# Second layer's square terms added by GpSimd, and the one-hots in a different step

### What does this kernel compute?

```python
x = layernorm(x + L0(x)); x = layernorm(x + L1(x)); x = layernorm(x + L2(x)); x = layernorm(x + L3(x))

def L1(h):                       # 8 times
    h = h + dt * (alph * 0.5 * (adj @ h - h) + h @ w_eff - h + x0)

def L2(x, adj, adj, nv1, nv2, W, b):
    outputs = [x]
    for a in (adj, adj, softmax(relu(nv1 @ nv2))):
        x1 = x * sum(a, axis=1); outputs.append(x1)
        x1 = x1 * sum(a, axis=1); outputs.append(x1)
    return concatenate(outputs) @ W + b

def L3(H, ..., src, dst):        # gathers and scatters by src and dst: one-hot matrices in the kernel
```

### What does the change do?

GpSimd adds the two scaled squares (both). VectorE then joins in three operations of 256 columns: P0*s plus that sum, P1*t added, P2 added, each with one operand in PSUM. ScalarE's scales become s*s and t*t, which VectorE makes once (squares). The one-hot steps 0 to 2 of GpSimd stand one Euler step earlier, the first ahead of the row gather, and S1 stands last, behind mates and split3.0. TensorE's waits for the banks of the terms are for the last of the three joins.

```diff
@@ -49,12 +49,12 @@
         hlo.0.1 h1.1.1 hlo.1.0 hlo.1.1 rank.0 z2 conv.0 conv.1 y0.0 y0.1 stats.0.0 chain.0.0 conv.2 conv.3 norm.0.0
         y0.2 y0.3 stats.0.1 chain.0.1 t1.0 t1.1 alpha norm.0.1 t1.2 t1.3 init.0 init.1 init.2 init.3 t.7 g.7 t.6
         soft.0 g.6 t.5 recip.0 rank.1 soft.1 g.5 t.4 recip.1 g.4 t.3 turn g.3 t.2 g.2 t.1 picked weights g.1 login
-        t.0 last.0 stats.1.0 t2.0 t2.1 chain.1.0 last.1 stats.1.1 chain.1.1 l2.0 l2s.0 l2t.0 t2.2 t2.3 l2.1 l2s.1
-        l2t.1 stats.2.0 chain.2.0 l2.2 shift.2.0 l2s.2 l2t.2 l2.3 stats.2.1 chain.2.1 l2s.3 l2t.3 stats.2.2
+        squares t.0 last.0 stats.1.0 t2.0 t2.1 chain.1.0 last.1 stats.1.1 chain.1.1 l2.0 l2s.0 l2t.0 t2.2 t2.3 l2.1
+        l2s.1 l2t.1 stats.2.0 chain.2.0 l2.2 shift.2.0 l2s.2 l2t.2 l2.3 stats.2.1 chain.2.1 l2s.3 l2t.3 stats.2.2
         chain.2.2 norm.2.1 split3.1 norm.2.2 split3.2 split3.3 gather.0 leaky gather.1 seg expcol shares expand
         mix.0 mix.1 wout.0 wout.1 stats.3.0 chain.3.0 stats.3.1 shift.3.0 chain.3.1 norm.3.0 shift.3.1 norm.3.1""",
-    "gpsimd": """const const2 nodes w1 xt.0 const3 xt.1 wd negn w2 fc nv apad q.0 q.1 g.7 q.2 g.6 q.3 g.5 l2sum g.4 q.4 rows
-        g.3 onehot.0 g.2 onehot.1 g.1 weights onehot.2 onehot.3 s1 mates split3.0""",
+    "gpsimd": """const const2 nodes w1 xt.0 const3 xt.1 wd negn w2 fc nv apad q.0 q.1 g.7 q.2 g.6 q.3 g.5 l2sum g.4 q.4
+        onehot.0 rows g.3 onehot.1 g.2 onehot.2 g.1 weights onehot.3 both.0 both.1 both.2 both.3 mates split3.0 s1""",
 }
 
 
@@ -303,7 +303,7 @@
 
         VECTOR_LOW = 2
 
-        AWAKE = ((3, "ones", 0), (2, "loop2", NB - 1), (4, "t.0", NB - 1), (3, "t2_lo.3", 0), (1, "l2_s.3", 0),
+        AWAKE = ((3, "ones", 0), (2, "loop2", NB - 1), (4, "t.0", NB - 1), (3, "t2_lo.3", 0), (1, "l2_all.3", 0),
                  (5, "exp_col", 0), (0, "bt.0", 0), (4, "loop2", NB - 1),
                  (2, "seg", 0), (5, "seg", 2), (2, "shares_0", 0))
         QV_BANK = (6, 4)
@@ -514,13 +514,19 @@
                 ins.then_inc(pool_done, 1)
                 gp.wait_ge(pool_done, pool["nv", 0])
 
+            def both(a):
+
+                sums = l2_sums[a % 2]
+                gp.wait_ge(act_done, act[f"l2.{a}", 1])
+                G.tensor_tensor(sums[:, :, 0, :], sums[:, :, 0, :], sums[:, :, 1, :], ALU.add).then_inc(pool_done, 1)
+
             def split3(a):
                 gp.wait_ge(act_done, act[f"x3_hi.{a}", 0])
                 G.tensor_tensor(gL[0][:, a], X[:, a], raw(gH[0][:, a]), ALU.subtract).then_inc(pool_done, 1)
 
             run({"const": const, "const2": const2, "const3": const3, "wd": wd, "w1": w1, "xt": xt, "fc": fc,
                  "w2": w2, "negn": neg_n_of, "q": q, "g": g_low, "l2sum": l2sum, "apad": apad, "nv": nv_low,
-                 "weights": weights, "nodes": nodes, "rows": rows, "onehot": onehot, "s1": s1, "mates": mates_of,
+                 "weights": weights, "nodes": nodes, "rows": rows, "onehot": onehot, "both": both, "s1": s1, "mates": mates_of,
                  "split3": split3}, ORDER["gpsimd"])
 
         @block.scalar
@@ -751,9 +757,11 @@
 
                 ac.wait_ge(pe_done, pe[f"l2_squares.{a}", 0])
                 if a >= 2:
-                    ac.wait_ge(dve_done, dve[f"l2_all.{a - 2}", 0])
+                    ac.wait_ge(dve_done, dve[f"l2_row.{a - 2}", 0])
+                if a == 0:
+                    ac.wait_ge(dve_done, dve["squares", 0])
                 squares = ps[:, L2_BANK[1][a], :].rearrange("p (b j d) -> p b j d", b=GB, j=2)
-                for j, sums in enumerate((row_sum, t_sum)):
+                for j, sums in enumerate((row_sq, t_sq)):
                     copy(l2_sums[a % 2][:, :, j, :], squares[:, :, j, :], scale=sums[:, a:a + 1]).then_inc(act_done, 1)
 
             def split3(a):
@@ -1041,24 +1049,28 @@
                 dv.wait_ge(act_done, act[f"t2_hi.{a}", 0])
                 done(V.tensor_tensor(TL[:, :, block_of(a)], turned(a % 2), raw(TH[:, :, block_of(a)]), ALU.subtract))
 
+            def squares():
+
+                dv.wait_ge(act_done, act[f"row_sum.{NB - 1}", 0])
+                dv.wait_ge(act_done, act["t_sum.1", 1])
+                V.tensor_tensor(row_sq, row_sum, row_sum, ALU.mult)
+                done(V.tensor_tensor(t_sq, t_sum, t_sum, ALU.mult))
+
             def l2(a):
 
-                sums, terms = l2_sums[a % 2], l2_terms(a)
-                dv.wait_ge(act_done, act[f"l2.{a}", 1])
+                dv.wait_ge(pool_done, pool[f"l2_both.{a}", 0])
                 dv.wait_ge(pe_done, pe[f"l2.{a}", 0])
-                done(V.tensor_tensor(sums[:, :, :, :].rearrange("p b j d -> p b (j d)"), terms[:, :, 0:2 * D],
-                                     sums[:, :, :, :].rearrange("p b j d -> p b (j d)"), ALU.add))
+                done(V.scalar_tensor_tensor(F[:, a], l2_terms(a)[:, :, 0:D], row_sum[:, a:a + 1],
+                                            l2_sums[a % 2][:, :, 0, :], ALU.mult, ALU.add))
 
             def l2_s(a):
-                sums = l2_sums[a % 2]
-                dv.wait_ge(dve_done, dve[f"l2_sum.{a}", 0])
-                done(V.scalar_tensor_tensor(F[:, a], sums[:, :, 0, :], row_sum[:, a:a + 1], l2_terms(a)[:, :, 2 * D:3 * D],
+                dv.wait_ge(dve_done, dve[f"l2_row.{a}", 0])
+                done(V.scalar_tensor_tensor(F[:, a], l2_terms(a)[:, :, D:2 * D], t_sum[:, a:a + 1], F[:, a],
                                             ALU.mult, ALU.add))
 
             def l2_t(a):
-                sums = l2_sums[a % 2]
                 dv.wait_ge(dve_done, dve[f"l2_s.{a}", 0])
-                done(V.scalar_tensor_tensor(F[:, a], sums[:, :, 1, :], t_sum[:, a:a + 1], F[:, a], ALU.mult, ALU.add))
+                done(V.tensor_tensor(F[:, a], l2_terms(a)[:, :, 2 * D:3 * D], F[:, a], ALU.add))
 
             def split3(a):
                 dv.wait_ge(act_done, act[f"x3_hi.{a}", 0])
@@ -1478,7 +1490,7 @@
                 done(last)
                 if a >= 2:
 
-                    pt.wait_ge(dve_done, dve[f"l2_s.{a - 2}", 0])
+                    pt.wait_ge(dve_done, dve[f"l2_all.{a - 2}", 0])
                 for b in range(GB):
                     for i, (lhs_t, rhs) in enumerate(three(TH[:, b, block_of(a)], TL[:, b, block_of(a)],
                                                            VH[:, 0:3, :], VL[:, 0:3, :])):
@@ -1514,7 +1526,7 @@
 
 
                 pt.wait_ge(pool_done, pool[f"onehot.{NB - 1}", 0])
-                pt.wait_ge(dve_done, dve["l2_s.2", 0])
+                pt.wait_ge(dve_done, dve["l2_all.2", 0])
                 gather_parts(((False, 0), (True, 0), (False, 1)))
 
             def gather():
@@ -1531,7 +1543,7 @@
             def score0():
 
                 pt.wait_ge(act_done, act["log", 0])
-                pt.wait_ge(dve_done, dve["l2_s.3", 0])
+                pt.wait_ge(dve_done, dve["l2_all.3", 0])
                 T.matmul(ps[0:HR, 3, 0:E], ones[0:1, 0:HR], log_a[:, :], start=True, stop=False)
 
             def score():
```

More of the change, by code:

```diff
@@ L89 @@
     "shift": [("shift", 1)],
-    "t2": [("t2_lo", 1)], "l2": [("l2_sum", 1)], "l2s": [("l2_s", 1)], "l2t": [("l2_all", 1)],
+    "t2": [("t2_lo", 1)], "l2": [("l2_row", 1)], "l2s": [("l2_s", 1)], "l2t": [("l2_all", 1)], "squares": [("squares", 1)],
     "split3": [("x3_lo", 1)], "gather": [("gather_lo", 2)], "leaky": [("leaky", 2)], "seg": [("seg", 3)],
@@ L96 @@
     "fc": [("centred", 1)], "w2": [("w2_lo", 1)], "negn": [("neg_n", 1)], "q": [("q_lo", 1)],
-    "g": [("g_lo", 3)], "apad": [("a_pad", 1)], "l2sum": [("l2_sum", 1)], "nv": [("nv", 1)],
+    "g": [("g_lo", 3)], "apad": [("a_pad", 1)], "l2sum": [("l2_sum", 1)], "both": [("l2_both", 1)], "nv": [("nv", 1)],
     "weights": [("v_lo", 1), ("w_lo", 1)], "nodes": [("nodes", 1)], "onehot": [("onehot", 1)], "s1": [("s1", 1)], "mates": [("mates", 1)],
@@ L245, in build_program @@
         r, r_inv, row_sum, c_neg, c_r, t_sum = (col(NB) for _ in range(6))
-        sig, rowmax, neg_max, exp_sum, recip, unlike = (col(NB) for _ in range(6))
+        sig, rowmax, neg_max, exp_sum, recip, unlike, row_sq, t_sq = (col(NB) for _ in range(8))
         mean_col, shift_col, done_col, eps_0, eps_1 = (col() for _ in range(5))
@@ L1123, in _ @@
                  "turn": turn, "picked": picked_of, "login": log_in, "t2": t2, "l2": l2, "l2s": l2_s, "l2t": l2_t,
-                 "split3": split3, "gather": gather, "leaky": leaky_of, "seg": seg_of, "expcol": expcol,
+                 "squares": squares, "split3": split3, "gather": gather, "leaky": leaky_of, "seg": seg_of, "expcol": expcol,
                  "shares": shares_of, "expand": expand, "mix": mix_of, "wout": wout}, ORDER["vector"])
```

### What does the profiler show before the change?

How to read it: one execution, slowest core, us unless ns; L and a number is a source line. 1 busy time by engine, 2 the same in 40 slices (tenths; PEclk the granted TensorE clock), 3 DMA queues, 4 the chain that set the end, 5 groups by cost and what they waited for, 6 DMA issues and landing times.

```text
span 125.3 us, 2479 instructions; the slowest of 8 cores (124.5 to 125.3 us)
## 1 busy us (share of the span) xinstructions
PE 112.7 (90%) x802; PEld 101.0 (81%) x802; DVE 95.4 (76%) x297; ACT 68.8 (55%) x198; POOL 57.5 (46%) x84
## 2 busy tenths in 40 slices
PE   4997999997999999999999999997989987899900
PEld 4987859995979999999999999996989633578900
DVE  0358998999962796999797969998889975663590
ACT  4339867647692550876593835252885833431261
POOL 6577050484010090724876989689998200000000
PEclk9999999999999999999999999999999999999995
DMA  3989920000000000000000600000000000000004
GB/s 98 235 233 320 284 108 8 3 5 0 0 0 5 0 3 5 0 0 3 5 0 0 173 0 0 0 5 0 0 3 3 0 5 0 0 0 0 0 0 167
DMA packets 2478, 5.23 MB, mean 42 GB/s; under 512 B 288, under 2 KB 928, under 8 KB 2464
## 3 DMA queue, kind: packets, MB, share of 16 engines
q1 hardware_dynamic: 2160, 4.40, 12.3%
q0 software_dynamic: 160, 0.52, 1.5%
q10 hardware_dynamic: 144, 0.13, 0.3%
HBM read 4.53 MB, written 0.52 MB: 40 GB/s over the span
## 4 chain that ended last, share of the span: by engine, by line
PE 54%; DVE 15%; POOL 12%; ACT 6%; DMA 6%; issue 3%; SPq 1%; DVEq 0%
PE ps L1135 14%; PE ps L1325 11%; PE ps L1339 10%; PE ps L1362 8%; DMA x_pack<-in_x_pack 6%; DVE stats L878 3%; POOL gL L441 2%; PE ps L1270 2%; DVE X L913 2%; PE ps L1160 2%; POOL ends_hot L489 1%; POOL mates L500 1%; POOL ends_hot L488 1%; DVE addend L944 1%; PE ps L1250 1%
## 5 line engine op out<-in xcount | busy, mean ns | idle before, releaser
L441 POOL TENSOR_TENSOR gL<-g,gH 128x256 fp32r<-128x256 f32 x21 | 16.2, 799 | 16.9 <-ACT gH L532 16.8
L532 ACT ACTIVATE gH<-g 128x256 fp32r<-128x256 f32 x28 | 11.0, 416 | 13.7 <-DVE g L950 13.4
L1325 PE MATMUL ps<-gH,BTH 128*128 128x256 f32 x128 | 16.9, 285 | 0.0
L1339 PE MATMUL ps<-gL,BTH 128*128 128x256 f32 x128 | 16.7, 283 | 0.0
L1325 PEld LDWEIGHTS ps<-gH,BTH 128*128 128x128 f32 x128 | 15.9, 190 | 0.1
L1339 PEld LDWEIGHTS ps<-gL,BTH 128*128 128x128 f32 x128 | 15.9, 191 | 0.1
L944 DVE SCALAR_TENSOR_TENSOR addend<-g,cols,ps 128x256 f32<-128x256 f32 x32 | 13.2, 469 | 2.2 <-ACT g L532 2.2
L950 DVE SCALAR_TENSOR_TENSOR g<-ps,cols,addend 128x256 f32<-128x256 f32 x28 | 12.0, 478 | 3.5 <-PE ps L1339 3.1
L1362 PE MATMUL ps<-QH,TH 128*128 128x256 f32 (+1 forms) x40 | 11.4, 285 | 0.0
L1362 PE MATMUL ps<-QL,TH 128*128 128x256 f32 (+1 forms) x40 | 11.2, 279 | 0.0
L1362 PE MATMUL ps<-QH,TL 128*128 128x256 f32 (+1 forms) x40 | 11.2, 279 | 0.0
(11 more groups left out here) (275 smaller groups left out, 313.5 us busy)
## 6 DMA issues: line engine op xcount, KB each, us to landing
adj_sb<-in_adj SPq DMA_DIRECT2D x4, 256.0 KB, 6.0
x<-in_x SPq DMA_DIRECT2D x1, 512.0 KB, 9.6
nv<-in_nv_pack SPq DMA_DIRECT2D x1, 512.0 KB, 10.5
l_pack<-in_l_pack SPq DMA_DIRECT2D x1, 512.0 KB, 11.0
x_pack<-in_x_pack SPq DMA_DIRECT2D x1, 384.5 KB, 3.8
x_pack<-in_x_pack SPq DMA_DIRECT2D x1, 256.0 KB, 7.1
w_pack<-in_w_pack SPq DMA_DIRECT2D x1, 256.0 KB, 8.6
out_x<-X SPq DMA_DIRECT2D x1, 256.0 KB, 2.7
```

What stands on the lines that cost most here:

```text
L441: G.tensor_tensor(gL[new][:, a], g[new][:, a], raw(gH[new][:, a]), ALU.subtract).then_inc(pool_done, 1)
L532: return A.activation(out_, in_, ACT.Copy, **more)
L1325: T.matmul(wide(a), BTH[:, m, block_of(a)], z[:, m], start=m == 0 and a % 2 == 0, stop=False, skip_group_check=True)
L1339: last = T.matmul(wide(a), BTH[:, m, block_of(a)], zl[:, m], start=False, stop=a % 2 == 1 and m == NB - 1, skip_group_check=True)
```

### How long did it take before?

| what | value |
|---|---|
| time, median of 3 runs | 127.15 us (126.88 to 127.18) |
| the profiled execution: its time, its span on the slowest core | 127.15 us, 125.3 us |
| PE busy | 112.7 us (90%) |
| DVE (VectorE) busy | 95.4 us (76%) |
| ACT (ScalarE) busy | 68.8 us (55%) |
| POOL (GpSimd) busy | 57.5 us (46%) |
| chain that ended last, by engine | PE 54%, DVE 15%, POOL 12%, ACT 6%, DMA 6% |

### What was predicted before the run?

It took TensorE, nearly gapless in the last Euler steps and waiting for GpSimd's low parts, and the second layer's ScalarE-VectorE-TensorE chain as bounds. 0.9 + 0.4 + 0.1 = 1.4 us on 127.15 gave 128.5 us, between 127.6 and 129.2.

### Faster or slower?

Slower: a run takes 2.1% more time than it did.

The changed kernel takes 129.88 us (median; 129.55 to 129.93) against 127.17 us of the kernel before, run beside it: a ratio of 1.0208, 95% interval 1.0186 to 1.0229. By the ratio that is 2.65 us slower. The spans of its eight cores are 127.3 to 127.7 us, against 124.5 to 125.3 us.

The account below looks back on a forecast made before the run.

Parts of the forecast that it names:

- the first: Euler steps: one-hot 0 ahead of the row gather ends the low parts of step 3 0.9 us later than TensorE wants them.
- the second: Second layer, first join: GpSimd's addition stands between ScalarE's squares and VectorE's join, delaying TensorE's third block; 0.4 us kept.
- the third: S1's new place: it runs while VectorE normalizes and splits, which may cost another 0.1 us.
- the later, shorter joins: Second layer, joins after the first block: they give back some of the 0.55 us more on that block, leaving 0.4 us.
- The later one-hots fit: Euler steps: the one-hots after the first end before their low parts are due, so no cost was counted.
- the rival: Low parts move under 1.4 us, TensorE never waits, four joins save 0.2 us each: 126.5 us; chance of over 0.3% faster 0.09.

### Why was the prediction wrong?

It said 128.5 us, slower by 1.4; the kernel took 129.88 us, slower by 2.65. The direction held. Of its three terms, summed to 1.4 us, the first came out a little low (0.9, measured 1.13), the second right in size but for a reason that it did not have (0.4, measured 0.38), and the third far too small (0.1, measured 0.77). Another 0.26 us stood in no term. Together the traces have 2.54 us.

The main cause of the loss is the new order of GpSimd's work, not the arithmetic that the change is about. The new order alone, with the old arithmetic, cost 1.16% (1.5 us) of the 2.08%. The new arithmetic alone, with the gather and one-hots 0 to 2 back in their places and the rest of GpSimd's list kept out of VectorE's way, cost 0.43% (0.55 us). One-hot 0 ahead of the row gather, alone, cost 1.13% (1.4 us timed, 1.1 us in its trace's Euler step). In the changed kernel, S1 (the one-hot of the source nodes, two GpSimd operations of 1.56 us) put back from behind the fourth layer's first split into idle time of the second layer gave 0.64% (0.8 us) back. Order and arithmetic together cost 0.5% more than one and the other: with both, S1 holds the addition of the noise longer (0.51 us against 0.28 with the order alone), GpSimd's addition and split meet two more small operations, and a saving that either brings can be had only once.

- *The one-hot ahead of the gather makes TensorE wait 0.9 us.* Right, and a little low: 1.13 us. The prediction had the low parts of Euler step 3 start at 71.96. They started at 71.92 in a trace in which the work ahead runs 0.27 us earlier, so 0.2 us later than forecast: the one-hot took 2.81 us instead of 2.67, since its second operation (1.07 us instead of 0.92) met VectorE's small ones, and the gather waited 0.18 us more. TensorE also waited for the first of the low parts, not only for the last. As forecast, nothing of it came back later: in the run with one-hot 0 alone moved, TensorE stood 1.10 us late behind the hole and 1.26 us late at its last matmuls.
- *The addition on GpSimd costs 0.4 us ahead of the second layer's third block.* The size is right, 0.38 us in the changed kernel and 0.38 with the arithmetic alone, but with some luck. 0.74 us of GpSimd enter the chain and VectorE's first operation of the join is 0.2 us shorter: that is the 0.55 us that the prediction reckoned for the first block, and with GpSimd's order the same in both kernels the addition cost 0.56 us. The prediction took 0.15 us off for the later, shorter joins. What gave 0.18 us back was not those but the third operation of the first join, from which the new order had taken S1 away: with the order alone changed it fell from 0.67 to 0.48 us. The later joins gave nothing that the traces show: behind the third block the arithmetic alone is 0.03 us slower.
- *S1 beside VectorE's normalization costs 0.1 us.* This is the step that failed. It measured 0.77 us. The operation that adds the noise to the variances took 0.51 us for 0.16, the pair of normalizations 1.02 for 0.60, and ScalarE and TensorE stood behind them: TensorE's wait ahead of the product of the second block's low part is 0.80 us, where it was 0.58. With S1 moved away the lengths fell back to 0.16 and 0.60. The prediction had in the trace of the kernel before the price to fear: a split of two tensors in SBUF took VectorE 0.82 us beside GpSimd's low parts, where such a split takes 0.42 with GpSimd idle. It guessed 0.1 us without looking at what lay beside S1's new place. From the timeline of the kernel before:

```profile
70.53 0.82 DVE L957 TENSOR_TENSOR gL<-g,gH 128x256 fp32r<-128x256 f32 x1
```

- *No term stood for what else GpSimd does beside VectorE's small operations.* That was 0.26 us, which stay when S1 is moved away. Two small operations are longer: 0.34 us for 0.17 beside GpSimd's last addition, and 0.54 for 0.16 beside its split, which the matrices of the mates, ahead of it, had held back to 100.88 us. With mates in halves and out of the way too, those two took 0.16 and 0.24 us, and the loss behind the third block was 0.03 us. That these are mates alone was not run.
- *The later one-hots fit.* Right in the changed kernel: behind the hole TensorE runs its rows unbroken. But there is little room. With the low parts of step 3 put ahead of the gather, the first hole closed and one of 0.8 us opened a step later, where the low parts started late and took 3.02 us beside VectorE's product of the gathered rows; the time fell by 0.3 us instead of 0.9.
- *A faster end (126.5 us) needs low parts that are early enough and four shorter joins that come through whole.* Neither came, and the rival fell. Its own sum was off as well: four times 0.2 us from 127.15 is 126.35.

The Trainium skill, "SBUF — State Buffer", section "Who interferes with whom", says that a VectorE instruction with two SBUF inputs contends with a GpSimd instruction that reads SBUF, and that one with at most one SBUF input outside the two-port modes does not. Most lengths agree with it: the two-input additions grew to 0.51 and 0.54 us, while the new joins with one input in PSUM kept 0.42 to 0.48 us also beside mates. The third operation of the old join, with two inputs in SBUF, took 0.67 us beside S1, where it took 0.48 us otherwise. Two readings do not decide: the normalizations have one SBUF input each and grew from 0.60 to 1.02 us, and no trace shows in which mode they ran; and in the kernel with the new order and the old arithmetic a two-input addition that started 0.07 us after S1's first operation took 0.16 us, no longer than alone.

### What carries over to other kernels?

When helper work of a side engine is moved, price three things at its new place: how much slack the engine that waits for what now comes later has (here 1.4 us, against a step of 2.8), what enters the chain (0.74 us of addition to save 0.2 of join), and which operations of the neighbour run beside it. The last was the largest error here. Price the old place as well: S1 had cost 0.18 us where it stood. Moving one step only to close one hole can open the next: look for a gap as long as the step (idle times of 1.7 and 2.3 us ahead of the first two additions took the halves of S1 at no cost that the trace shows). And read more than one core: with the new order alone, two of eight cores show a loss of 0.13 us beside the normalization, and the six others, which fit the time, one of 0.55 to 0.59.

### What did the runs show of the hardware?

How long GpSimd's S1 operation held VectorE could be read on eight cores, in the changed kernel and in the one with the new order and the old arithmetic. The small addition (two SBUF inputs) that began after S1's second operation ended 0.69 to 0.70 us after that operation had begun, on all sixteen cores, whether it had started 0.19 us behind it (0.51 us long) or 0.41 us behind it (0.28 us long). S1's operation takes 1.56 us, so the addition was not held for the whole of it.

The second of the two normalizations started 0.87 to 0.88 us after S1's operation. On fourteen of the sixteen cores it took 0.76 us instead of 0.34 and ended 0.08 us after S1's operation did. Timeline of the changed kernel, VectorE alone, from 104.1 us (S1's operation there is 103.13 to 104.69):

```profile
104.01 0.76 DVE L921 TENSOR_SCALAR X<-F,moments,rstds 128x128 f32<-128x128 f32 x1
```

On the two remaining cores, both in the kernel with the old arithmetic, it took no more than 0.34 us, and S1's operation took 1.67 us instead of 1.56. So one of the two waited, VectorE for 0.42 us or GpSimd for 0.11 us, and the starts, which agree within 0.01 us between these two cores and the six others of that run, do not tell which. What decides it was not tried.
